# A bounds check on every indirect DMA of a graph attention kernel

## The chip, the cores and the metric

The kernel runs on one core of one Trainium2 chip. The time is the device time in microseconds of one execution. In the texts PE is TensorE, DVE is VectorE, ACT is ScalarE, POOL is GpSimd and SP is the engine that issues most plain DMAs.

## The reference

`x` is 6250 nodes by 512 values. 100000 edges join nodes `src` and `dst`, and each edge has a bias for each of 8 heads. The reference is one attention layer over the graph, then a small network with a residual:

```
q, k, v = layernorm(x) @ Wq + bq, @ Wk + bk, @ Wv + bv      # (6250, 8, 64) each
logits  = einsum('ehd,ehd->eh', q[src] / 8, k[dst]) + edge_attr_8
p       = exp(logits - segment_max(logits, src)[src])
y       = segment_sum(p / segment_sum(p, src)[src] * v[dst], src)
x       = x + y @ Wo + bo
x       = x + ffn(layernorm(x))     # three 160-wide layers on a few decoded columns, then one-hot columns added
```

The edges come sorted by `dst`; the softmax runs over edges with the same `src`.

## The kernel before

**Edges are sorted into windows first.** The 6250 nodes are W = 49 windows of 128. The edges lie in on-chip memory as 128 partitions by TS = 782 columns. 127 x 782 = 99314 edges fill the partitions 0 to 126; partition 127 holds TAIL = 686 edges, and its last 96 columns are padding, for which VectorE sets `srcI` to 8191. Its window number `hiF` is then 63, above the last real one, 48.

**Prelude.** VectorE splits `src` into window (`hiF`) and place in the window (`loF`), and writes `inv`, a column value for each edge: 0 for real ones, and for the padding records 128 T + c (c from 0 to 95), so that each has a row of its own behind the 128 T rows proper (lines 842 to 848). T = 832 is the number of tiles of 128 edges after sorting.

**Histogram and scatter.** The columns are taken in NCH = 98 chunks of 8. TensorE and VectorE count edges by window, then find each edge's rank and its place in the sorted order. The function `place(c, i)` ends with line 1043, which adds `inv` and writes the row numbers `ridx[:, c % 4, :]` (four chunks deep). GpSimd waits for them (`s_ridx`) and issues one indirect DMA for each column, 782 in all (line 548): 128 records of 10 words (8 biases, place in the window, `dst`) go to the rows `ridx` of the DRAM tensor `recd`. Line 1042 makes VectorE wait until the scatters of chunk c - 4 have landed. The layer norm and the projections to q, k and v run in the same stretch on the other engines. SP fills `recd` with default records beforehand (line 376) and reads it back when all scatters have landed (line 445). A default record has `dst` = 0.

**K pass.** GpSimd issues 832 indirect gathers (line 561), each of 128 rows of 512 words of `Kd` by the indices `dstS[:, t]`, into a ring of 16 tiles. TensorE spreads the q rows with one-hot matmuls (1603, ring of three bank pairs), VectorE multiplies (1114) and reduces (1121) two tiles at a time. `s_rd` frees the ring's buffers.

**V pass.** GpSimd clears 16 windows of the sum (566), then issues 832 gathers of 128 rows of 520 words of `Vd` (line 571), a ring of VR = 16 tiles. ScalarE scales heads 5 to 7 (731), VectorE heads 0 to 4 (1257), TensorE sums over edges (1661), VectorE adds the result to the window's sum (1270, whose window is read from a register). `s_yt` frees the ring's buffers.

**Last stretch.** Output projection, residual, layer norm and the small network, window by window. GpSimd only adds (577).

The order on GpSimd's queue is the order of its program: a few memsets and 80 comparisons of 49 columns, the 782 scatters, 832 K gathers, 832 V gathers, 49 additions. `Queue.wait_ge` issues a wait only when the value has not been waited for.

Of the kernel before, what the change touches and what calls it, by code (L numbers as in the profile page):

```python
# [17 lines left out]
def build(nc, x, src, dst, attr, wq, bq, wk, bk, wv, bv, wo, bo, waT, ba, wsT, bs, out):  # L18
    f32, i32 = mybir.dt.float32, mybir.dt.int32
    bf16, u16 = mybir.dt.bfloat16, mybir.dt.uint16  # L20
    ALU, ACT, AX = mybir.AluOpType, mybir.ActivationFunctionType, mybir.AxisListType
    N, E, D = 6250, 100000, 512
    W = 49
    TS = 782
    T = 832
    NB = T // 16
    NH = T // 8
    REC = 10
# [4 lines left out]
    TAIL = E - FULL  # L33
# [8 lines left out]
    with ctx:  # L42
        def sb(name, shape, dt):
            return ctx.enter_context(nc.sbuf_tensor(name, shape, dt))

        def dram(name, shape, dt):
            return nc.dram_tensor(name, shape, dt, kind="Internal").ap()

        def sem(name):
            return ctx.enter_context(nc.semaphore(name))  # L50

        def sems(name, n):
            return [sem(f"{name}{i}") for i in range(n)]
# [1 line left out]
        Qd = dram("q_scratch", (W * 128, D), f32)  # L55
        Kd = dram("k_scratch", (N, D), f32)
        Vd = dram("v_scratch", (N, YW), f32)
        recd = dram("rec_scratch", (128 * T + TS - TAIL, REC), f32)
        loTd = dram("lo_rows", (TS * 128,), bf16)
        srcTd = dram("src_rows", (TS * 128,), u16)  # L60
        loSd = dram("lo_sorted", (T * 128,), bf16)
# [5 lines left out]
        R2 = sb("R2", [128, T * REC], f32)  # L67
# [3 lines left out]
        iotaF = sb("iotaF", [128, 128], f32)  # L71
        pidx = sb("pidx", [128, 1], f32)
        loS = sb("loS", [128, T], f32)
        dstS = sb("dstS", [128, T], i32)
# [10 lines left out]
        def carve(base, start=0):  # L85
            at = [start]

            def take(n, dt=f32):
                words = n if dt in (f32, i32) else (n + 1) // 2
                v = base[:, at[0]:at[0] + words]  # L90
                at[0] += words
                assert at[0] <= base.shape[1], (base.name, at[0])
                return v if dt == f32 else v.bitcast(dt)
            return take
# [5 lines left out]
        a = carve(R1)  # L100
# [16 lines left out]
        hiF = a(TS)  # L117
        inv = a(TS)
# [5 lines left out]
        rec = R3[:, :].rearrange("p (t r) -> p t r", r=REC)  # L124
# [22 lines left out]
        GB = a2(8 * W).rearrange("p (t n) -> p t n", n=W)  # L147
# [3 lines left out]
        ridx = small[:, 64:96].bitcast(i32).rearrange("p (a t) -> p a t", a=4)  # L151
# [26 lines left out]
        s_v = sem("s_v")  # L178
        s_z = sem("s_z")
        s_src, s_dst, s_def, s_attr, s_wqkv = sem("s_src"), sem("s_dst"), sem("s_def"), sem("s_attr"), sem("s_wqkv")  # L180
        s_edge = sem("s_edge")
# [15 lines left out]
        s_sc = sems("s_sc", 4)  # L197
# [39 lines left out]
        s_rec, s_q, s_qz = sem("s_rec"), sem("s_q"), sem("s_qz")  # L237
# [7 lines left out]
        KR = 16  # L245
# [10 lines left out]
        s_k = sems("s_k", KR // 2)  # L256
# [12 lines left out]
        VR = 16  # L269

        s_v2 = s_k + sems("s_v2", VR - KR // 2)
        v_base = [16 * T // (KR // 2) if i < KR // 2 else 0 for i in range(VR)]
        Vr = [b7(YW) for _ in range(VR)]
# [53 lines left out]
        def _(e):  # L327
            q = Queue(e)
# [43 lines left out]
            for i, b_ in enumerate((bq, bk, bv)):  # L372
                e.dma_start(Bf[0][0:32, 16 * i:16 * i + 16], b_.rearrange("(p n) -> p n", n=16)).then_inc(s_bl, 16)
            e.dma_start(Bf[1][0:32, 0:16], bo.rearrange("(p n) -> p n", n=16)).then_inc(s_bl, 16)
            q.wait_ge(s_iota, 5)
            e.dma_start(recd[0:128 * T, :].rearrange("(p a n) r -> p a (n r)", p=128, n=32),
                        defT.rearrange("p (a n) -> p a n", a=1).broadcast_to([128, T // 32, 32 * REC])).then_inc(s_def, 16)

            q.wait_ge(s_fwz, 6)
# [62 lines left out]
            q.wait_ge(s_stv, 3 * W)  # L442
            q.wait_ge(s_ridx, NCH)
            q.wait_ge(s_rank, TS)
            e.dma_start(R2[:, :], recd[0:128 * T, :].rearrange("(p t) r -> p (t r)", p=128)).then_inc(s_rec, 16)
            q.wait_ge(s_sfb, 7)
            for st, dd in ((loTb, loSd), (sfb, sfd)):
                e.dma_start(dd[0:768 * 128].rearrange("(c p n) -> p c n", p=128, n=128), st[:, 0:6, :]).then_inc(s_ss, 16)
# [76 lines left out]
        @block.gpsimd  # L525
        def _(e):
            q = Queue(e)
            e.iota(iotaI, pattern=[[1, 128]], base=0, channel_multiplier=0).then_inc(s_iota, 1)
            e.iota(pI, pattern=[[0, 1]], base=0, channel_multiplier=1).then_inc(s_iota, 1)
            e.memset(R2[:, TAIL * 8:TS * 8], 0.0).then_inc(s_iota, 1)  # L530
            e.memset(defT, 0.0).then_inc(s_iota, 1)
            q.wait_ge(s_iota, 4)
            e.memset(defT.rearrange("p (t r) -> p t r", r=REC)[:, :, 8:9], -1.0).then_inc(s_iota, 1)
            for c in range(1, NCH, 10):
                n = chn[c]
                q.wait_ge(s_edge, 1)
                q.wait_ge(s_cv, 1)
                q.wait_ge(s_hist, c - NR + 1)
                for j in range(n):
                    ins = e.tensor_scalar(Bbf[c % NR][:, j // 2, :, j % 2], iotaF[:, 0:W], hiF[:, 8 * c + j:8 * c + j + 1], None, ALU.is_equal)  # L540
                ins.then_inc(s_hp, 1)
            e.iota(wI, pattern=[[128, 7]], base=0, channel_multiplier=1).then_inc(s_iota, 1)
            for c in range(NCH):
                q.wait_ge(s_bias, 1)
                q.wait_ge(s_def, 16)
                q.wait_ge(s_ridx, c + 1)
                for j in range(chn[c]):
                    e.indirect_dma_start(recd, bass.IndirectOffsetOnAxis(ap=ridx[:, c % 4, j:j + 1], axis=0), rec[:, 8 * c + j, :], None).then_inc(s_sc[c % 4], 16)  # L548


            q.wait_ge(s_loS, 2)
            q.wait_ge(s_L, 1)
            q.wait_ge(s_wb, 8)
            for i in range(3):
                q.wait_ge(s_st[i], 16 * W)
            q.wait_ge(s_pj, 3 * W)
            q.wait_ge(s_stv, 3 * W)
            for t in range(T):

                q.wait_ge(s_rd, t // 2 - KR // 2 + 1)  # L560
                e.indirect_dma_start(Kr[t // 2 % (KR // 2)][:, 512 * (t % 2):512 * (t % 2) + 512], None, Kd,  # L561
                                     bass.IndirectOffsetOnAxis(ap=dstS[:, t:t + 1], axis=0)).then_inc(s_k[t // 2 % (KR // 2)], 16)


            q.wait_ge(s_q1, T)
            e.memset(R1[:, 0:YP * YW], 0.0).then_inc(s_y0p, 1)
            for t in range(T):
                if t < VR:
                    q.wait_ge(s_rd, T // 2)
                q.wait_ge(s_yt, t - VR + 1)  # L570
                e.indirect_dma_start(Vr[t % VR], None, Vd, bass.IndirectOffsetOnAxis(ap=dstS[:, t:t + 1], axis=0)).then_inc(s_v2[t % VR], 16)  # L571


            def f_xs(w):
                n = rows_of[w]
                q.wait_ge(s_xn, w + 1)
                e.tensor_tensor(xr[w % XR][0:n, :], xr[w % XR][0:n, :], xn[w % 4][0:n, :], ALU.add).then_inc(s_xs, 1)  # L577

            for w in range(W):
                f_xs(w)  # L580
# [232 lines left out]
        def _(e):  # L813
            q = Queue(e)
            nv = 0
# [14 lines left out]
            for t_ in (W1a, W1s, W1b, W2t, b01, b2r):  # L830
# [7 lines left out]
            e.tensor_copy(hiF, tI).then_inc(s_edge, 1)  # L838
            q.wait_ge(s_edge, 1)
            e.scalar_tensor_tensor(rec[:, :, 8:9].rearrange("p t a -> p (t a)"), hiF, -128.0, srcF, ALU.mult, ALU.add).then_inc(s_edge, 1)  # L840

            e.memset(inv[:, 0:TAIL], 0.0).then_inc(s_v, 1)
            e.tensor_scalar(GB[:, 0, :], iotaF[:, 0:W], 128.0 * T, None, ALU.add).then_inc(s_v, 1)
            e.tensor_scalar(GB[:, 1, :], iotaF[:, W:2 * W], 128.0 * T, None, ALU.add).then_inc(s_v, 1)
            nv += 3
            q.wait_ge(s_v, nv)
            e.scalar_tensor_tensor(inv[:, TAIL:TS], hiF[:, TAIL:TS], 48.5, GB[:, 0:2, :].rearrange("p a n -> p (a n)")[:, 0:TS - TAIL],
                                   ALU.is_gt, ALU.mult).then_inc(s_edge, 1)
            q.wait_ge(s_edge, 2)
            e.tensor_scalar(nlo0, rec[:, :, 8:9].rearrange("p t a -> p (t a)"), -1.0, None, ALU.mult).then_inc(s_edge, 1)  # L850
            e.tensor_copy(lo16, rec[:, :, 8:9].rearrange("p t a -> p (t a)")).then_inc(s_edge, 1)
# [4 lines left out]
            for c in range(7):  # L856
                n = min(128, TS - 128 * c)
# [958 lines left out]
```

## Time and profile before

| | |
|---|---|
| median of 3 runs | 3973.48 us (3972.73 to 3975.78) |
| profiled execution, its own time | 3972.73 us |
| its span | 3970.9 us |
| busy: PE, DVE, POOL, ACT | 82%, 77%, 64%, 40% |
| software DMA queue (GpSimd's): packets, MB | 158144, 443.78 |

The span is the time from the first to the last instruction in the trace, 1.8 us less than the execution's own time. A busy share is an average over the whole span. In the trace, the span of a GpSimd DMA is the time in which the engine handles the instruction; the transfer lands later.

### The profile page before, as it was taken

What the parts mean: (1) busy time and instruction counts of PE and PEld (TensorE: products, weight loads), DVE (VectorE), ACT (ScalarE), POOL (GpSimd) and SP (SyncE); (2) the same over time, 40 slices, a digit from 0 to 9 for tenths busy, and PEclk for the clock granted to TensorE, in tenths of its full rate; (3) what the DMA queues carried; (4) which work ended last, traced back from release to release, by engine and by line L of the source; (5) the groups of instructions that cost most, each with busy time, mean ns of one, the idle gap of its engine ahead of it and who ended that gap; (6) DMA issues with size and microseconds to landing.
All of it is one profiled execution on the core that took longest, in us unless ns stands there. A gap on an engine that the chain in (4) does not pass through costs nothing. (4 is left out here: it accounts for less than half of the span.)

```text
span 3970.9 us, 46880 instructions
## 1 busy us (share of the span) xinstructions
PE 3251.2 (82%) x12499; PEld 1740.2 (44%) x12499; DVE 3046.2 (77%) x7930; ACT 1569.7 (40%) x3864; POOL 2531.8 (64%) x2586
## 2 busy tenths in 40 slices
PE   5799898888824777777777688888888888899998
PEld 3455454444411222222222266665566655344443
DVE  7676666666625999999999888888888888565654
ACT  4443333333302222222222267777677776222222
POOL 4377777777775777777777777777777777011110
PEclk8899898888957999999999989999999999899998
DMA  5243343333337777777777868888888788211111
GB/s 146 80 128 113 97 112 104 100 105 101 102 117 240 233 241 235 235 237 237 238 237 238 211 200 229 238 235 235 229 231 234 234 235 204 68 48 43 53 43 37
DMA packets 280166, 663.66 MB, mean 167 GB/s; under 512 B 85022, under 2 KB 88934, under 8 KB 279652
## 3 DMA queue, kind: packets, MB, share of 16 engines
q0 software_dynamic: 158144, 443.78, 39.4%
q1 hardware_dynamic: 115416, 204.10, 16.3%
q10 hardware_dynamic: 6348, 12.80, 0.9%
q8 instruction: 106, 1.74, 0.2%
q14 instruction: 152, 1.25, 0.1%
HBM read 599.96 MB, written 60.50 MB: 166 GB/s over the span
## 5 line engine op out<-in xcount | busy, mean ns | idle before, releaser
L1661 PE MATMUL banks<-R,small 128*128 128x260 f32 x3328 | 894.4, 408 | 156.3 <-DVE R L1257 138.0
L571 POOL DMA_INDIRECT R<-v_scratch,dstS x832 | 829.2, 997 | 262.0 <-issue 159.7
L561 POOL DMA_INDIRECT R<-k_scratch,dstS x832 | 791.9, 952 | 291.1 <-issue 261.3
L548 POOL DMA_INDIRECT rec_scratch<-R,small x782 | 770.5, 985 | 282.9 <-issue 237.4
L1603 PE MATMUL banks<-R,small 128*128 x1664 | 799.5, 614 | 184.9 <-DVE R L1114 149.2
L1661 PEld LDWEIGHTS banks<-R,small 128*128 128x128 f32 x3328 | 593.4, 195 | 404.3 <-DVE R L1257 313.4
L731 ACT ACTIVATE R<-R 128x65 f32<-128x65 f32 x2496 | 663.1, 339 | 268.3 <-DMA R<-v_scratch,dstS 263.7
L1530 PE MATMUL banks<-R 128*128 128x512 f32 (+1 forms) x1176 | 610.9, 668 | 62.0 <-ACT R L597 61.8
L1270 DVE TENSOR_TENSOR R<-R,banks 128x520 f32 x832 | 571.2, 686 | 24.2 <-PE banks L1661 18.3
L1603 PEld LDWEIGHTS banks<-R,small 128*128 128x128 f32 x1664 | 292.2, 191 | 653.1 <-issue 653.1
L1114 DVE TENSOR_TENSOR R<-banks,R 128x1024 f32<-128x1024 f32 x416 | 503.8, 1211 | 79.8 <-DMA R<-k_scratch,dstS 43.1
L1121 DVE TENSOR_REDUCE R<-R 128x16 f32<-128x1024 f32 x416 | 502.1, 1207 | 0.0
L1257 DVE TENSOR_TENSOR R<-R 128x325 f32<-128x325 f32 x832 | 407.0, 489 | 108.2 <-DMA R<-v_scratch,dstS 106.2
L686 ACT ACTIVATE small<-rowR,npidx 128x1024 f32<-128x1024 bf16 x104 | 119.5, 1149 | 804.1 <-PE banks L1603 776.6
L1530 PEld LDWEIGHTS banks<-R 128*128 128x128 f32 (+1 forms) x1176 | 239.4, 214 | 321.5 <-issue 254.8
L577 POOL TENSOR_TENSOR R<-R 128x512 f32<-128x512 f32 (+1 forms) x49 | 66.8, 1380 | 491.4 <-DVE R L1363 491.4
L608 ACT ACTIVATE R<-banks 128x512 f32<-128x512 f32 (+1 forms) x147 | 87.9, 598 | 554.3 <-PE banks L1533 554.3
L1003 DVE SCALAR_TENSOR_TENSOR R<-R 128x128 f32<-128x128 uint16 x782 | 268.1, 344 | 7.8 <-DMA R<-src_rows 7.8
L1565 PE MATMUL banks<-R 128*128 128x49 f32 x1564 | 208.4, 302 | 68.2 <-issue 38.3
L1043 DVE SCALAR_TENSOR_TENSOR small<-R 128x8 int32<-128x8 f32 x98 | 16.3, 167 | 309.4 <-DMA rec_scratch<-R,small 309.4
L1695 PE MATMUL banks<-R 128*128 128x512 f32 (+1 forms) x392 | 232.6, 704 | 3.0 <-DMA R<-in_L_gnn_Wo_dram 1.6
L1565 PEld LDWEIGHTS banks<-R 128*128 128x128 f32 x1564 | 195.1, 203 | 88.5 <-issue 56.5
(226 smaller groups left out, 3228.1 us busy)
## 6 DMA issues: line engine op xcount, KB each, us to landing
rowR<-lo_sorted SPq DMA_DIRECT2D x104, 512.0 KB, 5.8
rowR<-lo_rows SPq DMA_DIRECT2D x97, 256.0 KB, 3.9
R<-src_rows SPq DMA_DIRECT2D x97, 256.0 KB
R<-in_x_dram SPq DMA_DIRECT2D x96, 256.0 KB, 2.9
R<-k_scratch,dstS POOLq DMA_INDIRECT x832, 3.9
R<-v_scratch,dstS POOLq DMA_INDIRECT x832, 3.9
rec_scratch<-R,small POOLq DMA_INDIRECT x782
v_scratch<-R SPq DMA_DIRECT2D x48, 260.0 KB
```

What stands on the lines that cost most here:

```text
L548: e.indirect_dma_start(recd, bass.IndirectOffsetOnAxis(ap=ridx[:, c % 4, j:j + 1], axis=0), rec[:, 8 * c + j, :], None).then_inc(s_sc[c % ...
L561: e.indirect_dma_start(Kr[t // 2 % (KR // 2)][:, 512 * (t % 2):512 * (t % 2) + 512], None, Kd, bass.IndirectOffsetOnAxis(ap=dstS[:, t:t + ...
L571: e.indirect_dma_start(Vr[t % VR], None, Vd, bass.IndirectOffsetOnAxis(ap=dstS[:, t:t + 1], axis=0)).then_inc(s_v2[t % VR], 16)
L731: ins = e.activation(heads(Vr[t % VR], h, h + 1), heads(Vr[t % VR], h, h + 1), ACT.Copy, scale=ph[:, h:h + 1])
L1114: e.tensor_tensor(Kr[i % (KR // 2)], QB[i % 3], Kr[i % (KR // 2)], ALU.mult).then_inc(s_pr, 1)
L1121: e.tensor_reduce(flat(Lr[k][:, 2 * (i % 8):2 * (i % 8) + 2, :]), Kr[i % (KR // 2)].rearrange("p (h d) -> p h d", d=64), AX.X, ALU.add).th ...
L1257: e.tensor_tensor(heads(Vr[t % VR], 0, HA2), heads(Vr[t % VR], 0, HA2), ph[:, 0:HA2].rearrange("p (h a) -> p h a", a=1).broadcast_to([128, ...
L1270: e.tensor_tensor(yw, yw, YB[t % 3].rearrange("p (q n) -> p q n", q=2)[:, :, 0:260], ALU.add).then_inc(s_ya, 1)
L1530: e.matmul(bank[0:n, :], xT[w % 2][:, c, 0:n], W3[m][:, c, :], start=(c == 0), stop=False)
L1565: ins = e.matmul(BK[GK[c % 3]][:, j * W:(j + 1) * W], AT[c % 3][:, j, :], Cs[c % 3][:, :, j], start=True, stop=True)
L1603: e.matmul(QB[t // 2 % 3][:, 512 * (t % 2):512 * (t % 2) + 512], ohT[(t // 8) % 2][:, t % 8, :], Qall[:, bass.ds(e.snap(win[t % 16], min_v ...
L1661: ins = e.matmul(YB[t % 3][:, 512 * i:512 * i + 260], o, Vr[t % VR][:, 260 * i:260 * i + 260], start=True, stop=True)
```

## The change

The limits of a bounds check are put in two registers on GpSimd (the last row of the record tensor, the last node). All indirect DMAs get the check; one whose index is above the limit is skipped (`oob_is_err=False`). The 96 extra rows of `recd` are gone, and the padding records get 2^20 added to their row number, which is above the limit. The computed result is the same.

```
-        recd = dram("rec_scratch", (128 * T + TS - TAIL, REC), f32)
+        recd = dram("rec_scratch", (128 * T, REC), f32)
...
-            e.dma_start(recd[0:128 * T, :].rearrange("(p a n) r -> p a (n r)", p=128, n=32),
+            e.dma_start(recd.rearrange("(p a n) r -> p a (n r)", p=128, n=32),
...
-            e.dma_start(R2[:, :], recd[0:128 * T, :].rearrange("(p t) r -> p (t r)", p=128)).then_inc(s_rec, 16)
+            e.dma_start(R2[:, :], recd.rearrange("(p t) r -> p (t r)", p=128)).then_inc(s_rec, 16)
...
         @block.gpsimd
         def _(e):
             q = Queue(e)
+            last_rec, last_node = e.alloc_register("last_rec"), e.alloc_register("last_node")
+            e.reg_mov(last_rec, 128 * T - 1)
+            e.reg_mov(last_node, N - 1)
...
                 for j in range(chn[c]):
-                    e.indirect_dma_start(recd, bass.IndirectOffsetOnAxis(ap=ridx[:, c % 4, j:j + 1], axis=0), rec[:, 8 * c + j, :], None).then_inc(s_sc[c % 4], 16)
+                    e.indirect_dma_start(recd, bass.IndirectOffsetOnAxis(ap=ridx[:, c % 4, j:j + 1], axis=0), rec[:, 8 * c + j, :], None,
+                                         bounds_check=last_rec, oob_is_err=False).then_inc(s_sc[c % 4], 16)
...
                 e.indirect_dma_start(Kr[t // 2 % (KR // 2)][:, 512 * (t % 2):512 * (t % 2) + 512], None, Kd,
-                                     bass.IndirectOffsetOnAxis(ap=dstS[:, t:t + 1], axis=0)).then_inc(s_k[t // 2 % (KR // 2)], 16)
+                                     bass.IndirectOffsetOnAxis(ap=dstS[:, t:t + 1], axis=0),
+                                     bounds_check=last_node, oob_is_err=False).then_inc(s_k[t // 2 % (KR // 2)], 16)
...
-                e.indirect_dma_start(Vr[t % VR], None, Vd, bass.IndirectOffsetOnAxis(ap=dstS[:, t:t + 1], axis=0)).then_inc(s_v2[t % VR], 16)
+                e.indirect_dma_start(Vr[t % VR], None, Vd, bass.IndirectOffsetOnAxis(ap=dstS[:, t:t + 1], axis=0),
+                                     bounds_check=last_node, oob_is_err=False).then_inc(s_v2[t % VR], 16)
...
-            e.memset(inv[:, 0:TAIL], 0.0).then_inc(s_v, 1)
-            e.tensor_scalar(GB[:, 0, :], iotaF[:, 0:W], 128.0 * T, None, ALU.add).then_inc(s_v, 1)
-            e.tensor_scalar(GB[:, 1, :], iotaF[:, W:2 * W], 128.0 * T, None, ALU.add).then_inc(s_v, 1)
-            nv += 3
-            q.wait_ge(s_v, nv)
-            e.scalar_tensor_tensor(inv[:, TAIL:TS], hiF[:, TAIL:TS], 48.5, GB[:, 0:2, :].rearrange("p a n -> p (a n)")[:, 0:TS - TAIL],
-                                   ALU.is_gt, ALU.mult).then_inc(s_edge, 1)
+            e.tensor_scalar(inv, hiF, 48.5, 1048576.0, ALU.is_gt, ALU.mult).then_inc(s_edge, 1)
```

## Rows read from the trace of the kernel before

**Rows 1.** The page: busy time, share of the span and instructions, engine by engine.
```profile
PE 3251.2 (82%) x12499; PEld 1740.2 (44%) x12499; DVE 3046.2 (77%) x7930; ACT 1569.7 (40%) x3864; POOL 2531.8 (64%) x2586
```

**Rows 2.** Scatter, K, V stretches: bounds, length; PE, PEld, DVE, ACT, POOL busy; clock, DMA.
```profile
171.32:1185.00 1013.68, 836.88 (x3693) 465.22 (x3692) 630.05 (x3008) 316.84 (x412) 770.32 (x782) 0.88 0.37 107
1205.70:2268.00 1062.30, 802.07 (x1703) 295.22 (x1703) 984.16 (x997) 238.78 (x208) 791.62 (x832) 0.98 0.79 235
2287.10:3376.00 1088.90, 929.96 (x4322) 665.90 (x4323) 951.63 (x1918) 766.49 (x2742) 829.16 (x832) 0.97 0.80 228
```

**Rows 3.** GpSimd's groups: busy us, mean ns, idle us before and what ended it.
```profile
L571 POOL DMA_INDIRECT R<-v_scratch,dstS x832 | 829.2, 997 | 262.0 <-issue 159.7 <-PE banks L1661 99.5 <-DVE R L1121 2.7
L561 POOL DMA_INDIRECT R<-k_scratch,dstS x832 | 791.9, 952 | 291.1 <-issue 261.3 <-DVE R L1121 29.8
L548 POOL DMA_INDIRECT rec_scratch<-R,small x782 | 770.5, 985 | 282.9 <-issue 237.4 <-DVE small L1043 45.6
```

**Rows 4.** Timeline of GpSimd, two scatters and two K gathers: start, duration, idle before.
```profile
599.37 0.96 POOL L548 DMA_INDIRECT rec_scratch<-R,small  x1 [0.30 <-issue]
600.63 0.96 POOL L548 DMA_INDIRECT rec_scratch<-R,small  x1 [0.31 <-issue]
...
1500.71 0.95 POOL L561 DMA_INDIRECT R<-k_scratch,dstS  x1 [0.30 <-issue]
1501.97 0.95 POOL L561 DMA_INDIRECT R<-k_scratch,dstS  x1 [0.30 <-issue]
```

**Rows 5.** Waits of the whole run: engine, line, waited for: total us, times, longest.
```profile
DVE small L1043 <- DMA rec_scratch<-R,small: 309.4, 78, 7.9
ACT R L731 <- DMA R<-v_scratch,dstS: 263.7, 347, 2.8
...
DVE R L1257 <- DMA R<-v_scratch,dstS: 106.2, 122, 2.6
```

**Rows 6.** Timeline of VectorE in the prelude.
```profile
7.50 0.63 DVE L842 MEMSET R<- 128x686 f32 x1
...
8.48 0.29 DVE L847 SCALAR_TENSOR_TENSOR R<-R 128x96 f32<-128x96 f32 x1
8.69 0.87 DVE L850 TENSOR_SCALAR loS<-R 128x782 f32<-128x782 f32 x1
9.47 0.89 DVE L851 CAST R<-R 128x782 bf16<-128x782 f32 x1
```

**Rows 7.** Timeline of VectorE ahead of the first scatter.
```profile
159.35 0.35 DVE L1003 SCALAR_TENSOR_TENSOR R<-R 128x128 f32<-128x128 uint16 x1 [7.80 <-DMA R<-src_rows]
```

**Rows 8.** GpSimd's groups by shape, plain operations: busy us, mean ns.
```profile
L577 POOL TENSOR_TENSOR R<-R 128x512 f32<-128x512 f32 x48 | 65.5, 1382 | 479.5 <-DVE R L1363 479.5
...
L566 POOL MEMSET R<- 128x8320 f32 x1 | 7.0, 7032 | 9.1 <-PE banks L1603 9.1
...
L528 POOL IOTA R<- 128x128 int32 x1 | 0.2, 230 | 0.4 <-POOLq L1802 0.4
...
L529 POOL IOTA R<- 128x1 int32 x1 | 0.1, 120 | 0.0
```

**Rows 9.** The page's groups: a VectorE line addressed through registers.
```profile
L1270 DVE TENSOR_TENSOR R<-R,banks 128x520 f32 x832 | 571.2, 686 | 24.2 <-PE banks L1661 18.3
```

**Rows 10.** Timeline of VectorE near the end of the V pass.
```profile
3351.35 0.50 DVE L1257 TENSOR_TENSOR R<-R 128x325 f32<-128x325 f32 x1 [0.33 <-DMA R<-v_scratch,dstS]
3353.01 0.50 DVE L1257 TENSOR_TENSOR R<-R 128x325 f32<-128x325 f32 x1 [0.56 <-DMA R<-v_scratch,dstS]
```

**Rows 11.** Line 571, all V gathers: duration min/median/max in ns, and landing.
```profile
L571 POOL DMA_INDIRECT R<-v_scratch,dstS x832: 942/949/2524, 2287.1 to 3374.6; - x167
...
DMA to landing us min/median/max: 3.4/3.9/14.6
```

**Rows 12.** DMA issues between 3345 and 3392 us: count, median us to landing.
```profile
R<-v_scratch,dstS POOLq DMA_INDIRECT x24, 9.4
```

**Rows 13.** Timeline of GpSimd, the seventeenth V gather.
```profile
2312.50 0.95 POOL L571 DMA_INDIRECT R<-v_scratch,dstS  x1 [3.30 <-PE banks L1661]
```

## The prediction

> **What bounds the kernel now.** I read the page's busy shares first: TensorE 82%, VectorE 77%, GpSimd 64% [rows 1]. By those alone TensorE looks like the bound. They are averages over stages, so the second view is the table of three stretches [rows 2]: the scatter of edge records (171 to 1185 us), the pass that gathers K rows (1206 to 2268) and the pass that gathers V rows (2287 to 3376). In each of them GpSimd is busy for only 72% to 76%, and yet it is what sets the pace. The third and fourth views show why. The list of GpSimd's groups [rows 3] has three groups of indirect DMAs, 782 + 832 + 832 = 2446 in all, at 985, 952 and 997 ns in the mean, and idle time before them that is put down to "issue", which is no wait for anybody. The timeline of single DMAs [rows 4] shows it plainly: an indirect DMA takes 0.95 to 0.96 us, the engine then sits for 0.30 us, and the next one starts. The period is 1.25 to 1.27 us and repeats whatever the other engines do.
>
> Busy time and that fixed gap (I take 0.305 and 0.30 us) together fill the stretches. Scatter: 770.5 + 782 x 0.305 = 1009 of 1014 us. K: 791.9 + 832 x 0.30 = 1042 of 1062 us. V: 829.2 + 832 x 0.30 = 1079 of 1089 us [rows 2, 3]. The fifth view, the waits, confirms it from the other side [rows 5]: in the scatter VectorE waits 309.4 us for a slot of the four-deep index buffer, that is for scatters to land, and in the V pass ScalarE waits 263.7 us and VectorE 106.2 us for V tiles. GpSimd's waits for its consumers are small: in the V pass the idle time beyond the fixed gaps is 262.0 - 249.6 = 12 us. So each nanosecond by which an indirect DMA grows on GpSimd is paid nearly 2446 times, and 3.2 ns on each would already be 7.9 us, which is 0.2% of the run and about what a measurement of this kernel can tell from no change.
>
> **The change part by part.** (1) All 2446 indirect DMAs get a bounds check with a limit in a register, and an index above the limit is skipped instead of being written or read. (2) Two register moves stand at the head of GpSimd's program. (3) On VectorE four instructions in the prelude become one. (4) The 96 padding records of partition 127 are dropped instead of being written to 96 extra rows; the scratch tensor loses these rows.
>
> Parts 2 to 4 are small. Part 3: the memset at 7.50 us and the three small instructions behind it hold VectorE until 8.69, so 1.19 us; the single instruction over 782 elements that replaces them is like the one at 8.69, which holds the engine for 0.78 us until 9.47 [rows 6]. That is 0.4 us less. It is likely to be lost: before the first scatter VectorE sits 7.80 us waiting for the copied source rows [rows 7], so an earlier VectorE does not by itself bring the first scatter forward; I count 0.2 us, bounds 0 and 0.4. Part 2: two register instructions once, ahead of an engine that first has work of note at 171 us; nothing, at most 0.2 us for the two by the shortest instruction of that engine shown, 0.12 us [rows 8]. Part 4: 96 x 40 bytes less to write, 1 record of 128 in each of the last 96 scatters; the scatter's time does not depend on bytes (40 bytes per index take 0.96 us, 2048 bytes per index 0.95 [rows 4]), so nothing. Indices of the K and V gathers are all in range, so there the check can only cost.
>
> Part 1 is all that matters, and the trace of before shows no checked DMA. What I need is x, the time that a check adds to one indirect DMA. It has two places. The register operand is handled by the queue. Line 1270 on VectorE addresses its tile through registers, 832 times, and its whole idle time not put down to TensorE is 24.2 - 18.3 = 5.9 us, 7 ns each [rows 9]. So a register operand costs 0 to 7 ns; I take 0, because GpSimd's sequencer has 0.95 us of cover during each DMA.
>
> The comparison must be done where the 128 indices are turned into transfers, so I look for it inside the 0.95 us. Nothing hides it: GpSimd does one DMA at a time and its end is what the next waits for. Lower bound of x: 0, if the comparison is always made, or taken for many indices at once, or done beside a slower part of the same DMA; I also can't exclude that the checked form is handled more quickly, which is a rival below. Nearest rows for a walk of GpSimd over 128 values [rows 8]: the iota of 128 elements takes 230 ns and the iota of 1 element 120, so 110 ns for 127 more elements, 0.87 ns each; the memset of 8320 elements takes 7032 ns, 0.85 ns each. Upper bound: an operation with two inputs takes 1382 ns for 512 elements, 2.7 ns each, times 128 = 345 ns. I take the row it is nearest to: one simple pass, one compared value per index, 110 ns. Two such passes (compare, then select) would be 220 ns.
>
> Of what sets the end of such a DMA the rows show only one duration, 0.95 us [rows 4]. The Trainium skill, "Perfetto Trace Analysis", section "DMA Instruction — SWDGE (GPSIMD)", says that two DSPs generate the descriptors and that the profiler's end is that of the last one. By that rule a check that falls on the DSP that is done first would cost nothing and the run would stay at 3973, where the sum below gives 4235; no row here tells the two apart.
>
> Sum, against the profiled execution's own 3972.7 us (span 3970.9 and 1.8 around it; 0.8 under the median of 3973.5). 2446 x 0.110 = +269.1 us: +86.0 in the scatter, +91.5 in each pass. Against it stands what the passes have in slack. Near the end of the V pass VectorE starts on a tile 1.66 us after the one before, slower than GpSimd issues them [rows 10], and the 24 gathers issued last take 9.4 us in the median to land, against 3.9 in the whole pass [rows 11, 12]; these 24 are bound by the transfers, and 24 x 0.11 = 2.6 us of GpSimd's loss is covered. I take the same for the K pass. At the start of the V pass GpSimd waits 3.30 us for the first freed buffer [rows 13]; 16 DMAs x 0.11 = 1.8 us of its loss is covered there. Less 7.0 and less 0.2: 3972.7 + 269.1 - 7.2 = 4234.6 us, +6.6%. What is late next: the landing time (median 3.9 us) stays hidden, since 16 buffers at 1.3 us each are 21 us of cover, and so every consumer shifts by the same amount; VectorE's 984 and 952 us of work in the passes have more room than before.
>
> **The rivals.** *The check is free* (x under 3.2 ns). For it: the comparison may be made for many indices at once or beside a slower part, and the 0.01 us between scatter and gather show how little a different job for the same engine can matter [rows 4]. Against it: skipping needs the result before both the read and the write side of an element are made. Time 3973 (3965 to 3981). Also the case that the check is carried but never acted on.
>
> *The check is a second loop of its own kind.* The 949 ns for 128 indices, were they all per index, are 7.4 ns an index [rows 11]. If checking means loading each index again, branching and compacting, it may cost as much as making the transfers does: x from 345 up to 949 ns, so 3973 + 2446 x 0.345 = 4817 up to 6294. Against it: nothing in a pass of the engine costs that much per value in the rows of plain operations. The Trainium skill, "GPSIMD Engine Reference", section "3.1 Elementwise — side-by-side cycle accounting", prices data-dependent branching at about 12 cycles per element; at its 1.2 GHz that would be an estimate of 128 x 10 = 1280 ns per DMA and some 7100 us in all. No row here shows such a branch.
>
> *The other side: the checked form is quicker to handle.* Place: the 0.30 us gap or the 0.95 us itself. It decides from 3.2 ns per DMA. VectorE and TensorE limit what it can bring: the scatter stretch can't fall under TensorE's 837 us, K not under VectorE's 984, V not under 952 [rows 2], which is at most 177 + 78 + 137 = 392 us; half of it, 196, gives 3777. For it there is only that I can't see what the unchecked form does today; against it, that a check is additional work.
>
> **How the numbers follow.** One more pass of some kind over the indices (x from 7 to 345 ns): 0.72, likeliest 4235, its own range 3990 to 4800. Free: 0.10. Second loop, above 345 ns: 0.13. Quicker: 0.05. The range 3968 to 4800 holds the first case and nearly all of the second; left out are the two others, 0.18. Slower 0.85, same 0.10, faster 0.05.
>
> **What would show it.** In the changed profile the indirect DMA's usual duration (0.96 us in the scatter, 0.95 in the two passes) should read about 1.07 and 1.06, the gap stay at 0.30, and the three stretches grow by 86, 89 and 87 us, with ScalarE's and VectorE's waits for K and V tiles growing by about as much and the rest (prelude, last 595 us) unchanged. If the gap grows and the duration does not, the cost is in the queue and my place for it is wrong. If neither moves, the check is free. If the durations grow by more than 345 ns, it is the second loop. The prediction is wrong in its mechanism if the durations grow and the stretches do not follow, for then GpSimd wasn't the bound.

## The result: slower by 2.4%, about a third of the loss that was forecast

The changed kernel takes 4067.5 us in the median of 4 runs (4061.2 to 4068.7) against 3973.1 for the kernel before (3972.2 to 3975.8): ratio 1.0244, 95% interval 1.0227 to 1.0261. (The two medians alone give 1.0238; three more runs of the changed kernel are on record, 4075.3 to 4076.7 us.) The forecast was 4234.6 us, +262; measured is +94. The direction came true, and so did the reading that GpSimd's period sets the pace. The price of a check was forecast much too high, and for a wrong reason. That the time lies in the stated range says little: the range, 3968 to 4800 us, is 832 us wide.

The changed kernel's groups on GpSimd (busy us, mean ns, idle before) answer to [rows 3]. Lines moved: 551 is the scatter, 565 the K gather, 576 the V gather.

```profile
L576 POOL DMA_INDIRECT R<-v_scratch,dstS x832 | 874.2, 1051 | 260.9 <-issue 179.6 <-PE banks L1660 79.1 <-DVE R L1120 2.2
L565 POOL DMA_INDIRECT R<-k_scratch,dstS x832 | 832.1, 1000 | 291.1 <-issue 266.1 <-DVE R L1120 25.0
L551 POOL DMA_INDIRECT rec_scratch<-R,small x782 | 783.0, 1001 | 283.0 <-issue 237.6 <-DVE small L1042 45.4
```

The idle columns have not moved: 260.9, 291.1 and 283.0 us against 262.0, 291.1 and 282.9. The busy columns have, by 45.0, 40.2 and 12.5 us, 97.7 in all. The three lines one by one, in the changed kernel (min/median/max ns, first and last start in us):

```profile
L551 POOL DMA_INDIRECT rec_scratch<-R,small x782: 966/972/2191, 171.4 to 1196.3; - x196
L565 POOL DMA_INDIRECT R<-k_scratch,dstS x832: 994/998/1578, 1217.6 to 2319.5; - x167
L576 POOL DMA_INDIRECT R<-v_scratch,dstS x832: 994/998/2527, 2338.3 to 3470.2; - x167
```

And in the kernel before, the two lines that [rows 11] does not show:

```profile
L548 POOL DMA_INDIRECT rec_scratch<-R,small x782: 955/962/1797, 171.3 to 1184.3; - x196
L561 POOL DMA_INDIRECT R<-k_scratch,dstS x832: 942/949/1637, 1205.7 to 2267.3; - x167
```

A checked gather takes 998 ns in the median, 49 more than an unchecked one; a checked scatter takes 972, only 10 more. The gap between two DMAs is what it was. In the changed kernel's timeline (answers to [rows 4]):

```profile
599.71 0.97 POOL L551 DMA_INDIRECT rec_scratch<-R,small  x1 [0.30 <-issue]
600.99 0.97 POOL L551 DMA_INDIRECT rec_scratch<-R,small  x1 [0.30 <-issue]
...
1500.95 1.00 POOL L565 DMA_INDIRECT R<-k_scratch,dstS  x1 [0.30 <-issue]
1502.26 0.99 POOL L565 DMA_INDIRECT R<-k_scratch,dstS  x1 [0.31 <-issue]
```

From the first and last starts the whole difference of the two spans (4065.8 - 3970.9 = 94.9 us) can be laid out. First to last scatter: 1024.9 against 1013.0, +11.9. K gathers: 1101.9 against 1061.6, +40.3. V gathers: 1131.9 against 1087.5, +44.4. The two ends of the passes shorten a little: from the last K to the first V gather 18.8 against 19.8, and from the last V gather to the load of Wo, which starts the last stretch, 16.5 against 17.6 (it is issued at 3486.74 us, before at 3392.22). The rest is +0.4. That makes 94.9. The V pass grows by 3.6 us more than 832 x 49 ns, for its mean grew by 54 ns and not by 49. More of its DMAs are drawn out: in the trace 196 last over 50 ns longer than the median, by 43.8 us in all, against 164 and 39.5 us before. What draws them out isn't known.

The waits of the changed kernel, answers to [rows 5]: who waits for the transfers that GpSimd issues (total us, times, longest).

```profile
DVE small L1042 <- DMA rec_scratch<-R,small: 318.8, 80, 8.0
ACT R L737 <- DMA R<-v_scratch,dstS: 310.1, 431, 3.3
...
DVE R L1256 <- DMA R<-v_scratch,dstS: 125.4, 122, 3.1
```

ScalarE waits 310.1 us for V tiles against 263.7, +46: it inherits the V pass's loss nearly whole. VectorE waits 19 us more for V tiles, and for K tiles 80.2 us against 43.1.

### The profile page after: what moved, and what is told of

The parts are those of the page before. It is cut to its first block and busy times, and to the rows that moved or that the text cites. A ratio compares the mean times of both kernels' runs of the same rounds, so it can differ in the third digit from the quotient of the medians.

```text
span 4065.8 us, 46879 instructions
## 1 busy us (share of the span) xinstructions
PE 3293.8 (81%) x12499; PEld 1768.7 (44%) x12499; DVE 3054.7 (75%) x7927; ACT 1574.7 (39%) x3864; POOL 2629.5 (65%) x2586
## 3 DMA queue, kind: packets, MB, share of 16 engines
q14 instruction: 152, 1.25, 0.1%
## 5 line engine op out<-in xcount | busy, mean ns | idle before, releaser
L1660 PE MATMUL banks<-R,small 128*128 128x260 f32 x3328 | 912.9, 415 | 177.5 <-DVE R L1256 154.0
L576 POOL DMA_INDIRECT R<-v_scratch,dstS x832 | 874.2, 1051 | 260.9 <-issue 179.6
L565 POOL DMA_INDIRECT R<-k_scratch,dstS x832 | 832.1, 1000 | 291.1 <-issue 266.1
L1602 PE MATMUL banks<-R,small 128*128 x1664 | 818.2, 628 | 219.7 <-DVE R L1113 184.5
L551 POOL DMA_INDIRECT rec_scratch<-R,small x782 | 783.0, 1001 | 283.0 <-issue 237.6
L1660 PEld LDWEIGHTS banks<-R,small 128*128 128x128 f32 x3328 | 609.0, 199 | 431.5 <-DVE R L1256 338.9
L737 ACT ACTIVATE R<-R 128x65 f32<-128x65 f32 x2496 | 666.9, 340 | 313.5 <-DMA R<-v_scratch,dstS 310.1
L1602 PEld LDWEIGHTS banks<-R,small 128*128 128x128 f32 x1664 | 300.7, 195 | 697.9 <-issue 697.9
L1113 DVE TENSOR_TENSOR R<-banks,R 128x1024 f32<-128x1024 f32 x416 | 503.8, 1211 | 118.6 <-DMA R<-k_scratch,dstS 80.2
L1042 DVE SCALAR_TENSOR_TENSOR small<-R 128x8 int32<-128x8 f32 x98 | 16.5, 169 | 318.8 <-DMA rec_scratch<-R,small 318.8
```

The costliest lines, as they stand in the source:

```text
L737: ins = e.activation(heads(Vr[t % VR], h, h + 1), heads(Vr[t % VR], h, h + 1), ACT.Copy, scale=ph[:, h:h + 1])
L1113: e.tensor_tensor(Kr[i % (KR // 2)], QB[i % 3], Kr[i % (KR // 2)], ALU.mult).then_inc(s_pr, 1)
L1602: e.matmul(QB[t // 2 % 3][:, 512 * (t % 2):512 * (t % 2) + 512], ohT[(t // 8) % 2][:, t % 8, :], Qall[:, bass.ds(e.snap(win[t % 16], min_v ...
L1660: ins = e.matmul(YB[t % 3][:, 512 * i:512 * i + 260], o, Vr[t % VR][:, 260 * i:260 * i + 260], start=True, stop=True)
```

## The experiments

Ratios are against runs of the kernel before on the same chip.

**1. The check on the scatters alone.**

```
 indirect_dma_start(recd, ...)      # checked, as in the changed kernel
-indirect_dma_start(Kr..., Kd, ..., bounds_check=last_node, oob_is_err=False)
+indirect_dma_start(Kr..., Kd, ...)         # the V gather likewise
```

> Only the 782 scatters carry the check (and the prelude's shorter form); the K and V gathers are as before. Theory 1, the price is that of each kind as read from the changed kernel's medians (scatter 962 to 972 ns, +10): 782 x 10 = +8 us, about +10 with the rest of the change, 3983 us. Rival, one price for all checked DMAs (94 us / 2446 = 38 ns) and the small step in the scatter's median is chance: +30 us, 4003. Second rival, the scatter stretch has slack that hides it: 3973. The medians of the gathers go back to 949 ns under all of them.

Measured: 3975.7 us against 3965.8, ratio 1.0021 (1.0012 to 1.0030), so +8.3 us by the ratio and +9.8 between the medians. The scatter reads 974 ns, the gathers are back at 949:

```profile
L551 POOL DMA_INDIRECT rec_scratch<-R,small x782: 969/974/2078, 168.3 to 1193.3; - x196
L565 POOL DMA_INDIRECT R<-k_scratch,dstS x832: 943/949/1635, 1214.7 to 2276.7; - x167
```

The price by kind holds (+8 to +10); one price of 38 ns for all (+30 us) is out, and so is slack that hides it, since the interval stays above 1. The shorter prelude is part of this kernel too, so the few us are those of both together.

**2. The check on the K and V gathers alone.**

```
 indirect_dma_start(recd, ...)      # unchecked, with the 96 extra rows, as before
+indirect_dma_start(Kr..., Kd, ..., bounds_check=last_node, oob_is_err=False)
+indirect_dma_start(Vr..., Vd, ..., bounds_check=last_node, oob_is_err=False)
```

> Only the 832 K and 832 V gathers carry the check; the scatters and their extra rows are as before. Theory 1 (+49 ns on a gather): 1664 x 49 = +82 us, 4055 us. Rival, one price for all (38 ns): +64 us, 4037. The scatter's median goes back to 962 ns. If the two parts add up, this one and the scatter-only kernel together give the +94 us of the whole change.

Measured: 4054.5 us against 3965.8, ratio 1.0218 (1.0202 to 1.0233), so +86.5 us by the ratio and +88.6 between the medians.

```profile
L550 POOL DMA_INDIRECT rec_scratch<-R,small x782: 955/962/1993, 166.8 to 1181.0; - x196
L563 POOL DMA_INDIRECT R<-k_scratch,dstS x832: 995/1002/1585, 1202.7 to 2308.9; - x167
```

The price by kind said +82, the rival, at +64, is out. The gathers read 1002 ns here, 53 more than the 949 of experiment 1, and 1664 x 53 ns = 88 us fits the measured time better than 82. The two halves add up: 0.21% + 2.18% = 2.39%, the whole change 2.44%.

**3. Constants in the place of the registers.**

```
-bounds_check=last_rec / last_node
+bounds_check=128 * T - 1 / N - 1
```

> The changed kernel with the same two limits written as constants in the place of registers. Theory 1, the price is that of the check inside the DMA's handling: medians stay 972, 998, 998 ns and the time 4067 us. Rival, the price is that of the register operand: medians go back to 962, 949, 949 and the time to 3973 us.

Measured: 4062.5 us, ratio 1.0249 (1.0233 to 1.0265). The edit did not do what it was made for: a constant is moved to a register ahead of every DMA. The answers for the three DMA lines on GpSimd's queue show it:

```profile
L551 POOLq MOVE  x782: 29/29/35, 165.9 to 1173.2; - x196
L565 POOLq MOVE  x832: 29/29/29, 1209.3 to 2310.6; - x167
L576 POOLq MOVE  x832: 29/29/29, 2334.3 to 3455.4; - x167
```

So the DMA still has a register operand, and this run can't separate operand from check. It shows something else: 2446 moves of 29 ns, 71 us of work for the sequencer, cost nothing that shows (1.0249 against 1.0244, where 71 us would be 0.018). The sequencer has that much cover, as the prediction took it.

**4 and 5. The forms by themselves.** GpSimd alone issues 40 DMAs of each form.

```
+for _ in range(40):
+    indirect_dma_start(buf, None, x, off(ix))                                        # and checked,
+    indirect_dma_start(big_rows, off(ix), buf, None, bounds_check=lim, oob_is_err=False)   # and so on
```

> GpSimd alone issues 40 indirect DMAs of each of 21 forms, with nothing beside it; all of the reference's computation is left out and zeros are written to the output. Forms: gather or scatter, rows of 2048 or 40 bytes, 128 or 64 indices, each unchecked and checked; 32 indices gathered, both ways; all indices above the limit, gathered and scattered; a limit far above the indices. Theory side: the check is dear where the indices choose the row that is read (gather +49 ns at both row sizes) and cheap where they choose the row that is written (scatter +10 at both). Rival size: 2048-byte rows +49 and 40-byte rows +10 whichever way. On the number of indices: if each index is checked by itself, 64 indices cost half of 128 (about 25 ns) and 32 a quarter (12); if the check is one fixed step, all cost 49. A higher limit changes nothing. Skipped indices: no forecast better than that they aren't dearer than checked ones that pass.

First run, medians. Lines 65 and 68 gather 2048-byte rows by 128 indices, unchecked and checked; 71 and 74 the same by 64 indices; 77 and 80 gather 40-byte rows by 128 indices:

```profile
L65 POOL DMA_INDIRECT buf<-in_x_dram,ix x40: 942/946/1116, 47.6 to 96.6; - x40
L68 POOL DMA_INDIRECT buf<-in_x_dram,ix x40: 994/998/1010, 97.8 to 148.6; - x40
L71 POOL DMA_INDIRECT buf<-in_x_dram,ix x40: 893/900/925, 149.9 to 197.0; - x40
L74 POOL DMA_INDIRECT buf<-in_x_dram,ix x40: 932/937/952, 198.2 to 246.7; - x40
L77 POOL DMA_INDIRECT buf<-rec_rows,ix x40: 940/944/964, 247.9 to 296.6; - x40
L80 POOL DMA_INDIRECT buf<-rec_rows,ix x40: 992/997/1008, 297.9 to 348.7; - x40
...
L89 POOL DMA_INDIRECT big_rows<-buf,ix x40: 967/971/1036, 447.9 to 497.7; - x40
L92 POOL DMA_INDIRECT big_rows<-buf,ix x40: 983/984/997, 498.9 to 549.2; - x40
...
L101 POOL DMA_INDIRECT rec_rows<-buf,ix x40: 965/969/977, 647.0 to 696.7; - x40
L104 POOL DMA_INDIRECT rec_rows<-buf,ix x40: 982/982/997, 698.0 to 748.2; - x40
...
L119 POOL DMA_INDIRECT buf<-in_x_dram,ox x40: 994/998/1025, 941.1 to 991.9; - x40
L122 POOL DMA_INDIRECT rec_rows<-buf,ox x40: 982/982/1037, 993.2 to 1043.5; - x40
L125 POOL DMA_INDIRECT buf<-in_x_dram,ix x40: 994/998/1040, 1044.8 to 1095.6; - x40
```

Lines 89 and 92 scatter 2048-byte rows, 101 and 104 scatter 40-byte rows, 128 indices each. The side decides and the row size doesn't: gathers +52 and +53 ns, scatters +13 and +13. A limit far above the indices costs the same (125: 998). An index that is skipped costs GpSimd what one that passes costs (119: 998; 122: 982). With 64 indices a gather pays +37, and with 32 it pays +42 (862 to 904 ns): neither half and quarter, nor quite the fixed step of 49. A scatter by 64 indices pays +10 (897 to 907 ns). A second run went to fewer indices.

> GpSimd alone again, all of the reference's computation left out, zeros written. Gathers and scatters of 40-byte rows with 128, 96, 32 and 16 indices, unchecked and checked, then gathers of 2048-byte rows, each followed by a memset of 1, 128, 256, 512 or 768 words per partition. Theory: an indirect DMA is mostly a fixed step; 16 indices take 840 to 860 ns unchecked, and a checked gather costs 35 to 45 ns more there, a checked scatter about 8 to 10, so the check is mostly fixed too. Rival, the check is paid per index: at 16 indices it costs under 10 ns. For the memsets: the period with one word stays at 1.25 us; the longer ones show how much of the 0.30 us can be used: if all of it, 128 words (about 0.2 us) stay at 1.25 and 256 add 0.03 us; if only 0.12 us of it, every further nanosecond of the memset adds one from there on.

Gathers of 40-byte rows by 96 (lines 74, 77), 32 (80, 83) and 16 indices (86, 89), unchecked and checked; scatters by 16 indices (110, 113):

```profile
L74 POOL DMA_INDIRECT buf<-rec_rows,ix x40: 905/910/926, 149.6 to 197.0; - x40
L77 POOL DMA_INDIRECT buf<-rec_rows,ix x40: 949/953/976, 198.2 to 247.3; - x40
L80 POOL DMA_INDIRECT buf<-rec_rows,ix x40: 857/862/872, 248.5 to 294.1; - x40
L83 POOL DMA_INDIRECT buf<-rec_rows,ix x40: 900/904/908, 295.2 to 342.4; - x40
L86 POOL DMA_INDIRECT buf<-rec_rows,ix x40: 832/837/852, 343.6 to 388.2; - x40
L89 POOL DMA_INDIRECT buf<-rec_rows,ix x40: 875/879/883, 389.3 to 435.5; - x40
...
L110 POOL DMA_INDIRECT rec_rows<-buf,ix x40: 831/836/846, 730.2 to 774.8; - x40
L113 POOL DMA_INDIRECT rec_rows<-buf,ix x40: 837/842/855, 775.9 to 820.6; - x40
```

The check costs a gather 42 ns at 16 indices, 42 at 32, 43 at 96 and 53 at 128, and a scatter 6 at 16. A price per index would have fallen under 10 ns at 16 in the gather; it is out. The unchecked DMA itself is mostly fixed too: 16 indices take 837 ns and 128 take 944, so about 1 ns an index. (The scatter's 6 ns lies a little under the 8 to 10 that was expected.)

The other half of this run puts a memset behind each gather. With memsets of 118, 218, 325, 538 and 752 ns the period, from the first and last starts of each group of 40, is 1.25, 1.34, 1.45, 1.66 and 1.87 us. The shortest one adds nothing to the 1.25 us, and from the second on each further nanosecond of memset adds about one. So only some 0.13 us of the 0.30 can be used.

**6. A step of the forecast size: one byte cleared behind each K gather.**

```
 e.indirect_dma_start(Kr..., Kd, ...).then_inc(...)
+e.memset(padt[:, t:t + 1], 0)
```

> The kernel before, unchecked; behind each K gather GpSimd clears one byte per partition of an unused tile, work that nothing waits for. It measures what a step of the size that was forecast costs in time. Theory, GpSimd paces the pass: by however much the period of the gathers grows, read from single DMAs in the timeline (about 0.1 us if the memset costs only itself), the K stretch and the run grow by 832 times that less at most 3 us: +83 us at 0.1, 4050. Rival, the pass has slack of its own for GpSimd and small steps are absorbed in part: less than 70% of 832 times the step. The V pass and the scatter don't change.

Measured: ratio 0.9997 (0.9987 to 1.0006), no change. Neither side foresaw why: the period did not grow at all.

```profile
1499.88 0.95 POOL L562 DMA_INDIRECT R<-k_scratch,dstS  x1 [0.19 <-issue]
1500.83 0.12 POOL L564 MEMSET padt<- 128x1 uint8 x1
1501.14 0.95 POOL L562 DMA_INDIRECT R<-k_scratch,dstS  x1 [0.19 <-issue]
```

The memset of 0.12 us starts where the DMA ends, and the pause behind it is 0.19 us in the place of 0.30. The next gather starts 1.26 us after the one before, as ever. So the 0.30 us are no time in which GpSimd can't work. With the period unchanged this run can't test the theory that it was made for.

**7. A longer step.**

```
+q.wait_ge(s_pad, t)
+e.memset(padt[:, :], 0.0).then_inc(s_pad, 1)      # 320 words per partition
```

> The kernel before, unchecked; behind each K gather GpSimd clears 320 words per partition of an unused tile, about 0.35 us. The one-byte memset of 0.12 us before it fitted into the 0.30 us between two DMAs and moved neither the period nor the time, so the 0.30 us are not GpSimd's own work. Theory, the period is the sum of what GpSimd executes plus a pause of which at least 0.12 us can be used: the period of the K gathers grows from 1.25 us to between 1.31 (the whole pause usable) and 1.49 (0.19 stay as a pause), and the K stretch and the run grow by 832 times the growth, less at most 3 us: 4010 to 4170 us, 832 x step to within 5%. Rival, the stretch grows by clearly less than 832 times the growth of the period, since buffers and consumers absorb part.

Measured: 4153.1 us against 3966.4, ratio 1.0472 (1.0455 to 1.0489), +187 us.

```profile
1499.36 0.95 POOL L563 DMA_INDIRECT R<-k_scratch,dstS  x1 [0.17 <-issue]
1500.31 0.38 POOL L566 MEMSET padt<- 128x320 f32 x1
1500.85 0.95 POOL L563 DMA_INDIRECT R<-k_scratch,dstS  x1 [0.16 <-issue]
```

The period is 1.49 to 1.50 us: 0.95 + 0.38 + 0.165. About 0.13 us of the pause can be used and the rest stays behind any instruction; the second run of forms has the same 0.17 us behind a memset of 0.54 us. The period grew by 0.24 us, 832 x 0.24 = 200 us, and 187 us came, 93%. For the run as a whole that is outside the "within 5%" and the "at most 3 us less" of the expectation. In the K pass itself the theory holds: from the first to the last gather 1257.6 us pass (1196.7 to 2454.3) in the place of 1061.6, +196.0, which is 0.236 us for each of the 831 periods. So 4 of the missing 13 us are the rounding of the step. Another 6.0 are the time from the last K to the first V gather, which fell from 19.8 to 13.8 us (2454.3 to 2468.1); 24 x 0.24 = 5.8 us is what transfer-bound tiles at the end of the pass would cover. So a larger step also gets more cover there. The last 3 us are no more than what stretches that the edit leaves alone differ by between these two traces (V gathers 1084.2 against 1087.5 us, scatters 1006.1 against 1013.0). GpSimd paces the K pass.

**8. Padding tiles that read different rows.** (The kernel before, unchecked.)

```
 memset(defT[..., 8:9], -1.0)
+iota(defT[..., 9:10] as int32, pattern=[[1, 32], [0, 1]], channel_multiplier=48)
```

> The kernel before, unchecked; only the default records change: their dst is not 0 in all of them, but 48 p + n mod 32 for partition p, so that the padding tiles at the end gather 128 different rows in the place of row 0 128 times. Theory, the last 24 or so tiles of each pass land late because they all read one row: the median landing of the last 24 V gathers falls from 9.4 us to about 4, and the time from the last V gather's issue to the end of the pass (17.6 us) to 5 to 8 us, so about -10 us for the V pass and up to -10 for the K pass: 3950 us or so, -0.3 to -0.5%. Rival, they land late for another reason (rows of one window, or a backlog built up before): no change.

Measured: 3949.0 us against 3969.7, ratio 0.9947 (0.9934 to 0.9961), -21 us; faster than both kernels. The last V gathers (window 3320 to 3370 us; count, median landing in us) answer to [rows 12]:

```profile
R<-v_scratch,dstS POOLq DMA_INDIRECT x28, 3.8
```

They land in 3.8 us and not in 9.4, and the longest landing of any V gather is 6.9 us against 14.6 (K: 7.3 against 16.0). The last V gather is issued at 3354.7 and Wo's load at 3361.4, 6.7 us later against 17.6; from the last K to the first V gather it is 10.4 us (2261.6 to 2272.0) against 19.8. These two ends are 10.9 + 9.4 = 20.3 us shorter, about what the medians differ by. The traced execution is the quickest of this kernel and its span 30.4 us shorter than that of the trace of before; the other 10 us (2.4 ahead of the first scatter, 3.0 in the K and 4.8 in the V gathers, whose medians read 946 ns and not 949) are not put down to the edit. The edit changes only which rows are read, so the late landing came from 128 reads of one row.

**9. The same with the check: padding slots skipped.** (The changed kernel.)

```
 memset(defT[..., 8:9], -1.0)
+memset(defT[..., 9:10] as int32, 1048576)
```

> The changed kernel with the default records' dst above the limit, so that the gathers skip all padding slots. It asks what the check could give back where indices are really out of range. Theory: handling a skipped index costs GpSimd as much as one that passes (998 ns in both of the forms measured alone), so 1664 x 49 ns stay paid; only the late landings at the end of each pass go: 4067 less 10 to 20, 4047 to 4057 us. Rival, fewer transfers free the DMA engines or GpSimd beyond that: below 4040 us.

Measured: ratio 1.0199 to the kernel before (1.0184 to 1.0215), 4051.0 us. That is 0.45 points below the changed kernel's 1.0244, close to what spreading the rows gives without any check (0.53). The gathers stay at 999 and 1002 ns. The time lies in the 4047 to 4057 us of the theory, and the rival, below 4040, is out. Skipping spares the late landings, and GpSimd's price stays paid.

## Why the prediction came out as it did

**What bounds the kernel: right.** The reading that GpSimd's fixed period sets the pace, although it is the least loaded of the three large engines by share, is what the result rests on: 97.7 us more busy time on GpSimd gave 94.9 us more span. The checks on one part at a time add up. The fixed gap needs a correction: a memset of 0.12 us fits into it, so not every instruction added to GpSimd would be paid. (GpSimd's shares in the three stretches are 75% to 76% by [rows 2] and not 72% to 76%; nothing hangs on it.)

**Where the price lies: right.** The durations grew and the gap stayed at 0.30 us. The register operand as such was not separated from the check. But it is the same operand in gather and scatter, and they pay 49 and 10 ns. If it costs the same in both, it is at most 10 of the gather's 49 ns. The sequencer's cover was shown with 2446 moves of 29 ns.

**The term that was mis-sized: x, 110 ns for one pass over the indices.** Measured in the kernel: 49 ns in a gather and 10 in a scatter, 782 x 10 + 1664 x 49 = 89.4 us, where the sum had 269.1. The durations read 0.97 and 1.00 us and not 1.07 and 1.06. The step was to take the engine's price per element (0.87 ns from the iota, 0.85 from the memset [rows 8]) times 128. No such pass shows: the check of a gather costs 42 ns at 16 indices and 53 at 128, about 0.1 ns for each further index. The row was the wrong neighbour, a plain operation whose time grows with its elements, for a step that is mostly fixed. What the fixed 40 ns are spent on no run shows. The premise that one DMA's duration scales with its indices (7.4 ns an index, in the rival of the second loop) was wrong in the same way: it is about 1 ns, and some 820 ns are fixed. One x for all three groups was a second error: with 128 indices the check is four to five times cheaper where they choose the row to be written. Both could not be read from the trace of before, which has only one number of indices. But the bounds, 0 and 345 ns, were far apart, and the value was put by an analogy and not by evidence.

**Free check: wrong, but near for the scatter.** 8 us of 94 come from there. The Trainium skill says in "Perfetto Trace Analysis", section "DMA Instruction — SWDGE (GPSIMD)", that two DSPs generate the descriptors and that the profiled end is the last one's. A check on the DSP that is done first would then be free, and the run would have stayed at 3973 us; it took 4067.5. Two DSPs with unequal work could give a price that depends on the side, but no run shows either DSP, so that stays a conjecture.

**Second loop: wrong.** 49 ns is far below 345. By the 12 cycles per element that the Trainium skill, "GPSIMD Engine Reference", section "3.1 Elementwise — side-by-side cycle accounting", gives for data-dependent branching, the prediction's estimate was 1280 ns per DMA. The 49 ns measured are under 0.4 ns an index, so no such price is paid here, and skipped indices cost the same as passed ones (998 and 998 ns). Whether the check has a branch in it no run shows. **Quicker form: wrong;** no checked form was faster than its unchecked one.

**Cover at the ends of the passes: right in kind.** 24 tiles x 49 ns = 1.2 us each was covered by the transfers; read are 1.0 and 1.1. Experiment 8 shows the cause of those late tiles. The start of the V pass can be read too: the seventeenth gather starts 25.43 us after the first (2338.29 to 2363.72, behind a wait of 2.85 us), against 25.42 before (2287.08 to 2312.50). So the 16 x 49 ns = 0.8 us of loss were covered there, where the prediction had 1.8 by its larger x.

**The prelude.** The single instruction starts at 7.65 us and its follower at 8.12, so it holds VectorE for 0.47 us and not for 0.78; the saving is 0.7 us against the 0.4 forecast. As expected it is lost: the first scatter starts at 171.43 us against 171.32.

## What to carry to other kernels

When one engine works at a fixed period, look past its busy share. Multiply a change in its instruction by its count, but ask first whether the change lies inside the instruction or could fall into a pause. Where a price is unknown, a run of forms by themselves, at several sizes, settles in one go what an analogy can miss by a factor. Padding that reads one row 128 times is not free: give each slot a row of its own.

## What the runs showed of the hardware

An indirect gather takes GpSimd 837 ns for 16 indices and 944 for 128 (40-byte rows), and the row size doesn't matter (946 ns at 2048 bytes). A bounds check adds 37 to 53 ns to a gather (37 at 64 indices, 53 at 128) and 5 to 13 to a scatter. Behind a DMA stands a pause of 0.30 us; a memset behind it uses up to about 0.13 us of this, and 0.17 to 0.19 us stay. Gathers of 128 times the same row land in 9.4 us in the median when they follow each other at 1.25 us, against 3.8 us with rows spread.
